# Attention and experts by rows: the scores of both head pairs in one group behind the transposes, the tokens' low part ahead of the logits

## What was changed

The two waits for banks and the scores of heads 0 and 1 move in TensorE's list from behind V to behind the transpose of `tn`, so that the scores of heads 0 to 3 follow each other. On VectorE `tt_lo` moves from behind the third logits operation to ahead of the first. No operation is added, taken away or changed.

```diff
@@ TensorE, step2 @@
                     mm.then_inc(v_ready, 1)
 
-                    turn(1, (pT_s[2], n[2]), (yc_s[1], n[3] - 1), (lgt_s[0], n[1] - 1), (lgt_s[1], n[1] - 1))
-                    turn(1, (qlo_s, n[1]), (lgt_s[2], n[1] - 1), (lgt_s[3], n[1] - 1))
-                    scores(0, n[1])
                 if on[2]:
                     turn(1, (ya_s[1], n[4]), (klo_s, n[0] - 1), (pT_s[3], n[2] - 1))
                     probs_transposed(3, n[2])
...
                         mm = transpose(TT_BANK[:, t * P:(t + 1) * P], tn[:, t])
                     mm.then_inc(tt_ready, 1)
                 if on[1]:
+
+                    turn(1, (pT_s[2], n[2]), (yc_s[1], n[3] - 1), (lgt_s[0], n[1] - 1), (lgt_s[1], n[1] - 1))
+                    turn(1, (qlo_s, n[1]), (lgt_s[2], n[1] - 1), (lgt_s[3], n[1] - 1))
+                    scores(0, n[1])
 
                     turn(1, (ya_s[0], n[4]), (x1w_s, n[4]), (lgt_s[4], n[1] - 1), (lgt_s[5], n[1] - 1))
...
@@ VectorE, step2 @@
                     V.tensor_copy(xt[0][:], xt_f[:]).then_inc(xthi_s, 1)
+                if on[3]:
+                    till(dve, tthi_s, n[3])
+                    V.tensor_tensor(tt[1][:], TT_BANK[:, 0:L], tt[0][:].bitcast(F32), ALU.subtract).then_inc(ttlo_s, 1)
                 if on[1]:
                     logits(0, 1, n[1])
                     logits(0, 0, n[1])
                     logits(1, 0, n[1])
-                if on[3]:
-                    till(dve, tthi_s, n[3])
-                    V.tensor_tensor(tt[1][:], TT_BANK[:, 0:L], tt[0][:].bitcast(F32), ALU.subtract).then_inc(ttlo_s, 1)
-                if on[1]:
                     logits(1, 1, n[1])
```

## The computation

```python
n = layernorm(layernorm(x)) * gamma + beta           # first part
q, k, v, u = n @ Wq * C**-0.5, n @ Wk, n @ Wv, n @ Wu   # 4 heads of 64
logits = k q^T + 1e9 * (mask - 1) + (n @ Wb)         # per row and head: 256 x 256
att = softmax(logits) @ v * sigmoid(u + bu)
x = x + (att @ Wo + bo) * mask
t = layernorm(x)                                     # second part
p = softmax(t @ router_w + router_b); top 2, made to sum to one
out = x + sum over the two of p * (t @ expert_w + expert_b)
```

## Where the time went without the edit

| what | before |
|---|---|
| median of the runs | 3876.93 us |
| the profiled execution: its own time, its span | 3875.02 us, 3873.2 us |
| busy share: PE, PEld, DVE, ACT, POOL | 97%, 80%, 90%, 85%, 73% |
| granted TensorE clock, mean | 0.996 |
| chain that ended last | PE 89%, ACT 6%, issue 3%, DVE 1% |
| one logits operation on DVE (L861), mean | 417 ns, 2048 of them |
| one copy of transposed probabilities on ACT (L684), mean | 583 ns, 1024 of them |
| time from one transpose of `wt` to that of the next row | 14.13 us (2009.30 to 2023.43) |

### Profiler output for the unedited kernel

How to read it: one execution, slowest core, us unless ns; L and a number is a source line. 1 busy time by engine, 2 the same in 40 slices (tenths; PEclk the granted TensorE clock), 3 DMA queues, 4 the chain that set the end, 5 groups by cost and what they waited for, 6 DMA issues and landing times.

```text
span 3873.2 us, 121911 instructions
## 1 busy us (share of the span) xinstructions
PE 3760.9 (97%) x29700; PEld 3103.0 (80%) x29700; DVE 3497.5 (90%) x15831; ACT 3306.3 (85%) x9345; POOL 2829.3 (73%) x4324
## 2 busy tenths in 40 slices
PE   6889999999999999999999999999999999999997
PEld 3368888888888888888888888888888888888886
DVE  9969999999999999999999999999999999999997
ACT  7988888888888888888888888888888888888885
POOL 7957777777777777777777777777777777777775
PEclk9999999999999999999999999999999999999998
DMA  6510000000000000000000000000000000000000
GB/s 194 175 32 19 18 19 19 19 19 18 19 18 19 19 19 19 18 19 18 19 19 19 19 18 19 18 19 19 19 19 18 19 18 19 19 19 19 18 19 12
DMA packets 111719, 104.84 MB, mean 27 GB/s; under 512 B 10544, under 2 KB 110912, under 8 KB 111552
## 3 DMA queue, kind: packets, MB, share of 16 engines
q1 hardware_dynamic: 111680, 104.40, 8.6%
HBM read 69.75 MB, written 34.60 MB: 27 GB/s over the span
## 4 chain that ended last, share of the span: by engine, by line
PE 89%; ACT 6%; issue 3%; DVE 1%; POOL 0%; DMA 0%; ACTq 0%; SPq 0%; DVEq 0%; POOLq 0%
PE bank L456 41%; PE bank L415 17%; PE bank L507 12%; PE bank L552 6%; PE bank L483 6%; PE bank L560 4%; ACT pT L684 4%; PE bank L436 1%; ACT xg L651 1%; ACT xt L658 0%; DVE bn L811 0%; ACTq L275 0%; DMA xg<-in_x_dram 0%; ACT tt_hi L734 0%; POOL ln L1043 0%
## 5 line engine op out<-in xcount | busy, mean ns | idle before, releaser
L670 ACT ACTIVATE prob<-prob,neg_max 128x256 f32<-128x256 f32 x2048 | 1019.8, 503 | 4.7 <-DVE neg_max L861 4.7
L861 DVE CUSTOM_DVE_ANT_0 prob<-bank,neg_bias 128x256 f32<-128x256 f32 x2048 | 797.0, 417 | 49.2 <-issue 46.1
L882 DVE TENSOR_TENSOR Y<-bank,wt 128x384 f32<-128x384 f32 (+1 forms) x1536 | 751.4, 506 | 24.4 <-PE bank L456 2.1
L684 ACT COPY pT<-bank 128x512 f32<-128x512 f32 x1024 | 596.5, 583 | 122.6 <-PE bank L415 122.6
L1087 POOL TENSOR_TENSOR Y<-Y 128x512 f32<-128x512 f32 x512 | 665.1, 1299 | 7.2 <-DVE Y L882 7.2
L677 ACT ACTIVATE prob<-prob,rsum 128x256 f32<-128x256 f32 x1536 | 666.4, 501 | 0.6 <-DVE rsum L869 0.6
L1101 POOL TENSOR_TENSOR rstd<-ve,neg_half 128x2 f32<-128x2 f32 x256 | 182.4, 712 | 606.6 <-DVE ve L938 606.6
L456 PE MATMUL bank<-we_hi,tt_hi 128*128 128x384 f32 (+1 forms) x1536 | 535.6, 349 | 31.9 <-DVE tt_lo L960 3.2
L415 PE MATMUL bank<-ident,prob 128*128 128x128 f32 x4096 | 545.8, 276 | 3.3 <-DVE prob L874 1.3
L507 PE MATMUL bank<-pT,v_s 128*64 128x256 f32 x4096 | 499.8, 386 | 0.0
L456 PE MATMUL bank<-we_hi,tt_lo 128*128 128x384 f32 (+1 forms) x1536 | 494.1, 322 | 0.0
(11 more groups left out here) (120 smaller groups left out, 10734.3 us busy)
## 6 DMA issues: line engine op xcount, KB each, us to landing
xg<-in_x_dram SPq DMA_DIRECT2D x32, 1024.0 KB, 5.7
xin<-in_x_dram SPq DMA_DIRECT2D x256, 128.0 KB, 2.0
out_dram<-outb SPq DMA_DIRECT2D x256, 128.0 KB, 1.7
pair_bias<-pb SPq DMA_DIRECT2D x128, 8.0 KB
neg_bias<-pair_bias SPq DMA_DIRECT2D x1, 896.0 KB, 5.4
stage_e<-in_L_ffn_expert_w_dram SPq DMA_DIRECT2D x1, 512.0 KB, 6.6
mask_q<-in_L_conv_mask_dram SPq DMA_DIRECT2D x1, 256.0 KB, 3.3
stage_w<-in_L_conv_Wq_dram SPq DMA_DIRECT2D x1, 128.0 KB, 8.3
```

The lines of the kernel that those rows point to most:

```text
L670: nc.scalar.activation(prob[:, h, a], prob[:, h, a], ACT.Exp, scale=-1.0, bias=neg_max[:, h, a:a + 1], accum_out=sums[:, h, a:a + 1])\
L684: nc.scalar.copy(pT[:, h], PT_BANK[h][:]).then_inc(pT_s[h], 1)
L861: V.tensor_tensor_reduce(prob[:, h, a], SC_BANK[h][:, a * L:(a + 1) * L], neg_bias[:, h, a], 1.0, 0.0, ALU.add, ALU.min, neg_max[:, h, a:a ...
L882: V.tensor_tensor(Y[:, buf, t, first * D:(first + num) * D].rearrange("p (e c) -> p e c", e=num), bank[:, 0:num * D].rearrange("p (e c) -> ...
```

## On the chip

Change in run time: +5.7%.

The changed kernel takes 4098.31 us (median of four runs, 4097.54 to 4099.49) against 3877.19 us before on the same chip. The ratio is 1.057, 95% interval 1.0552 to 1.0589: 221 us, or 0.87 us for each of some 254 rows (221 / 254).

The account below looks back on a forecast made before the run. TensorE was taken to bound the row at 14.13 us, VectorE level with it; wt 0.5 us later, less 0.1 us to spare, plus hand-over, gave 0.45 to 0.5 us a row, 114 to 127 us: 3998 us, between 3945 and 4040.

Parts of the forecast that it names:

- VectorE runs level with TensorE: At the transpose of wt: wt ends at 2009.11, TensorE arrives about 2009.30, no more than about 0.1 us to spare.
- TensorE's gain of 73 us at the experts' third bank pair: TensorE's wait ahead of that pair, for tt_lo and the last probabilities copy, can go: 73.3 us, 0.29 us a row.
- When the tokens' low part would start: On VectorE: tt_hi ends near 2003.35 and tt_lo starts near 2003.4, 0.5 us earlier than before.
- The run from `tt_lo` to `wt`: On VectorE: 5.2 us without a break, joined by three logits operations: 6.2 us, so wt ends 0.5 us later.
- the forecast 121: Whole kernel: 0.45 to 0.5 us a row lost, 114 to 127 us over some 254 rows; 3998 us predicted.
- The way to the other side: VectorE's short routing operations shrink beside GpSimd, wt keeps pace, only the 73 us gain is left: 3804 us; faster 0.11.
- the scores cost TensorE the same wherever they stand: In TensorE's list: the scores of heads 0 and 1 cost the same 0.9 us in either place.

## Afterwards

### Why the prediction was right in direction and too small

**The main cause** of the 221 us is that VectorE has nothing to do between the high part of the next row's input and the high part of the tokens. Its first logits and `tt_lo` both hang on work behind the tokens' transpose, so it stands still 1.10 us a row (281 us over the run: 219.8 for `tt_hi`, 60.8 for the scores); before, three logits operations filled that time and left about 0.27 us. Everything up to the routing weights `wt` follows in one run, `wt` comes late, and TensorE waits for it 165 us that it did not wait before. That this stand is the cause is shown by two kernels: with `tt_lo` alone moved and TensorE's list untouched the kernel took 4086.5 us, and with the scores moved by only one transpose group, so that three logits still fit ahead of `tt_lo`, it took 3887.9 us, 12 us more than before, though VectorE stood still 0.45 us a row there. A stand costs where work that used to fill it has to follow behind it. What the late start costs depends on what lies behind it: about half of the 221 us are waits beside GpSimd in that run, which it no longer hides (below).

**That VectorE runs level with TensorE** and `wt` has hardly anything to spare: right, TensorE's wait for `wt` went from 2.9 to 165.3 us. TensorE's gain of 73 us at the experts' third bank pair came and was lost at `wt`.

**When the tokens' low part would start**: right. The forecast put it some 0.86 us behind the end of `xt_hi`; it came 0.85 us behind it. How long VectorE stands still ahead of `tt_lo` was thus in the forecast; what follows was not.

**The run from `tt_lo` to `wt`, forecast at 6.2 us**: this is the step that failed. It took 6.65 us in one row of the changed kernel (2007.50 to 2014.15). The forecast said that VectorE's work took 5.2 us "without a break" and added three logits, and missed two things. First, the logits need the scores as well as VectorE's time; TensorE now makes them after the tokens' transpose, and they come 0.22 us after `tt_lo` is done (60.8 us over the run). The forecast had no term for that wait. Second, the 5.2 us were not all work: the difference of the two best logits and the cast of their indices spend most of their time waiting for GpSimd's sums, and the first of them met a later sum and grew from 0.42 to 0.60 us in the mean (45 us over the run). Together that is 106 us, and 100 us are missing between the forecast 121 and the measured 221 us. In the row shown the two make 0.43 of the 0.45 us by which the run is longer than forecast (the difference took 0.68 us, against 0.47 in the row of the kernel before).

**How much of the loss is the wait beside GpSimd**: with the two operations and the comparison behind them made to read at most one tensor from SBUF, the changed kernel took 3970.6 us, 128 us less. The kernel before gained 20 us when its two operations were freed (its comparison was not held up). So without these waits the order of the change costs 115 us, and they are the other 106 of the 221 us. Before the change VectorE's short stops were nearly hidden behind TensorE (operations 138 us shorter, kernel 20 us faster); after it most of them lie on the path.

**The way to the other side**, that the short operations would shrink in their new place, went the other way: the difference of the two best logits grew by 0.18 us in the mean, the cast lost 0.04 us.

**That the scores cost TensorE the same wherever they stand** leaves out what they covered. TensorE's transposes of head 1 now wait 0.17 us a row for ScalarE's normalised probabilities (44.6 us over the run), and that work is 10% of the chain that ended last (`prob`, L678). This is no main cause, since nearly the whole loss also appears with TensorE's old list, but the runs do not show what it would cost alone.

What stays open: the shares of the two moves can't be given, as the tokens' low part alone costs 211 us, the scores alone 273 us and both together 221 us.

### What to carry to other kernels

An operation that has to wait for a long chain is best left with other ready work in front of it; moved ahead of that work it turns the work's time into a stand, even if its own consumer gets it sooner. Before moving one engine's block, ask what the next engine could do in the meantime, and whether that engine's run ends where somebody waits. When a run of one engine is "without a break", look at the length of its short operations: here a two-element subtraction of 0.4 us was a wait in disguise, and what it cost depended on whether the run was the path.

### What the runs showed of the hardware

A short VectorE operation can last nearly as long as a GpSimd operation beside it: the difference of two elements per partition took 0.14 us at the shortest and 0.68 us in the row of the changed kernel, where it ended 0.01 us after GpSimd's sum of 0.73 us. With the scores alone moved, where it mostly fell clear of that sum or near its end, the same instruction took 0.17 us in the mean. Where the inputs lie made the difference beside a sum. The cast of four indices took 0.56 us in the mean from SBUF to SBUF (0.16 us at the shortest) and 0.16 us from PSUM; the comparison beside the same GpSimd sum took 0.74 us with both inputs in SBUF and 0.18 us with one of them in PSUM.

The Trainium skill, "SBUF — State Buffer", section "Who interferes with whom", says that VectorE shares its second SBUF port pair with GpSimd, that an operation with two SBUF inputs (beside a GpSimd operation that reads SBUF) or a copy in a two-port mode contends for it, and that the loser is blocked for the other's whole instruction. The traces agree for the difference, the cast and the comparison (`gap`, `topf`, `oh`): in the rows shown each ended within 0.05 us of the GpSimd sum beside it, and the freed forms did not wait. No run here shows the ports themselves.

Not every such overlap holds VectorE up. In the kernel before, the comparison with both inputs in SBUF started together with GpSimd's sum and was not held:

```profile
2007.94 0.79 POOL L1131 TENSOR_TENSOR outb<-outb,x1w 128x256 f32<-128x256 f32 x1
2007.94 0.18 DVE L1000 TENSOR_TENSOR oh<-iota,topf 128x32 f32<-128x32 f32 x1
```

In the changed kernel the product `ohw`, also with two SBUF inputs, ran inside GpSimd's two scalings of the next input (lines below) and took 0.22 us in the mean, against 0.19 before. As far as GpSimd's spans tell, which the profile gives only roughly, that is no full block, unlike what this section of the Trainium skill says.

```profile
2013.22 0.89 POOL L1064 TENSOR_SCALAR xn<-xin,ln_row 128x128 f32<-128x128 f32 x2 [0.20 <-POOL ln_row L1060]
...
2013.72 0.23 DVE L1014 TENSOR_TENSOR ohw<-oh,w 128x32 f32<-128x32 f32 x1
```

Such a wait does not vanish when one operation is freed. With the difference and the cast out of the way, the comparison took the wait over (its mean went from 0.18 to 0.45 us), and only 55 of the 128 us were won until it was freed too.
